# Two moves in a graph-and-LSTM kernel: the first layer between the high parts on ScalarE, and two low parts behind the biases on VectorE

## The diff under test

ScalarE's order in a block was: high parts of columns 0 to 7, first layer, high parts 8 to 13. It becomes: high parts 0 to 4, first layer, high parts 5 to 13. VectorE's order was: low parts 6 and 7, two gate biases, one-hots of columns 8 to 11. It becomes: two gate biases, the one-hots, low parts 6 and 7. No operation is added or removed, and TensorE's and GpSimd's programs stay as they are.

```diff
@@ scalar, one(i, tiles, layers, gates)
-                some(0, 8)
+                some(0, 5)
                 if layers:
                     first_layer(i)
-                some(8, 14)
+                some(5, 14)
                 if layers:
                     e.wait_ge(s_var, i)
@@ vector, one(i, tiles, layers, gates)
                     e.tensor_tensor(h1T.low[:, :, :], between_T[:, :, :], h1T.high[:, :, :].bitcast(F32),
                                     ALU.subtract).then_inc(s_h1_low, 1)
-                lows(6, 8)
                 if gates:
                     gate_biases(i - 2, 0)
                     gate_biases(i - 2, 1)
                 hots(8, 12)
+                lows(6, 8)
                 if layers:
                     e.wait_ge(s_late, i)
```

## The program it belongs to

```python
x = x + gnn(layernorm(x))      # x: 6250 x 512, 100000 edges sorted by dst
x = x + lstm(layernorm(x))     # 6250 steps in sequence, four gates of 512

def gnn(x):
    agg = segment_sum(x[src], dst, num_segments=6250)
    h = relu((x + agg) @ W1 + b1)
    return relu(h @ W2 + b2)
```

## Where the time went without the edit

| | |
|---|---|
| median of 3 runs | 2719.39 us (2719.36 to 2723.95) |
| profiled execution, its own time | 2723.95 us |
| its span | 2722.3 us |
| mean granted TensorE clock | 0.973 |
| TensorE matmul busy | 2512.6 us, 92% |
| VectorE busy | 2156.8 us, 79% |
| ScalarE busy | 1570.2 us, 58% |
| GpSimd busy | 1035.9 us, 38% |

### One profiled run, no edit

The page is one execution under the profiler, slowest core; times in us unless marked ns, Lnnn a source line. Parts: engine busy times, 40 slices in busy tenths (PEclk is TensorE's granted clock), DMA queues, the critical chain, the costliest instruction groups (busy, mean ns, idle before and its releaser), DMA issues. The chain is left out here.

```text
span 2722.3 us, 47579 instructions
## 1 busy us (share of the span) xinstructions
PE 2512.6 (92%) x10762; PEld 1847.9 (68%) x10763; DVE 2156.8 (79%) x5752; ACT 1570.2 (58%) x3984; POOL 1035.9 (38%) x1010
## 2 busy tenths in 40 slices
PE   6987999999999989999959989999997999989996
PEld 4774887788888878877746656666665655556554
DVE  5846898888888878888848887777776777778886
ACT  4644555555555555555426655666664777757775
POOL 0307777777777767777530000000000000023332
PEclk9997999999999999999979999999998999999999
DMA  8547898888888878888756656777776566489995
GB/s 240 154 120 233 272 275 251 257 271 270 271 271 272 271 229 273 271 250 260 224 166 194 190 142 211 240 239 239 238 238 190 166 166 170 131 227 253 251 253 139
DMA packets 196506, 611.09 MB, mean 224 GB/s; under 512 B 41822, under 2 KB 51038, under 8 KB 166698
## 3 DMA queue, kind: packets, MB, share of 16 engines
q1 hardware_dynamic: 123632, 373.23, 45.6%
q0 software_dynamic: 72816, 237.24, 31.1%
HBM read 468.71 MB, written 141.62 MB: 224 GB/s over the span
## 5 line engine op out<-in xcount | busy, mean ns | idle before, releaser
L1491 PE MATMUL acc<-W_high,state 128*125 128x512 f32 x3008 | 922.5, 411 | 62.5 <-DVE state L1789 46.8
L801 POOL DMA_INDIRECT kept<-ln_table,kept x800 | 852.7, 1066 | 329.4 <-issue 215.9
L1491 PEld LDWEIGHTS acc<-W_high,state 128*125 128x125 f32 x3008 | 537.9, 187 | 233.2 <-ACT acc L1420 65.4
L836 ACT ACTIVATE high<-kept 128x512 fp32r<-128x512 f32 x800 | 457.7, 627 | 197.3 <-DMA kept<-ln_table,kept 145.1
L994 DVE TENSOR_TENSOR low_part<-kept,high 128x512 fp32r<-128x512 f32 x800 | 521.6, 691 | 28.8 <-ACT high L836 22.7
L1326 POOL TENSOR_TENSOR out<-h,lx 125x512 f32<-125x512 f32 x50 | 64.6, 1291 | 1118.1 <-DVE h L1814 1118.1
L884 PE MATMUL agg<-high,onehot 128*125 128x512 f32 x800 | 331.5, 414 | 20.5 <-DVE low_part L994 20.4
L884 PE MATMUL agg<-low_part,onehot 128*125 128x512 f32 x800 | 320.4, 401 | 0.0
L1491 PE MATMUL acc<-W_low,state 128*125 128x512 f32 x800 | 316.0, 395 | 0.0
L904 PE MATMUL gps<-Wx_high,zT_high 128*125 128x512 f32 x800 | 219.1, 395 | 0.8 <-ACT zT_high L871 0.8
L904 PE MATMUL gps<-Wx_low,zT_high 128*125 128x512 f32 x800 | 218.1, 394 | 0.0
(11 more groups left out here) (230 smaller groups left out, 4018.8 us busy)
## 6 DMA issues: line engine op xcount, KB each, us to landing
xg<-total_rows SPq DMA_DIRECT2D x100, 896.0 KB
xg<-gate_rows SPq DMA_DIRECT2D x88, 896.0 KB
gate_rows<-gout SPq DMA_DIRECT2D x200, 224.0 KB
total_rows<-total SPq DMA_DIRECT2D x50, 896.0 KB
kept<-ln_table,kept POOLq DMA_INDIRECT x800, 5.3
lx<-x_rows POOLq DMA_DIRECT2D x50, 250.0 KB, 7.3
out_dram<-out POOLq DMA_DIRECT2D x50, 250.0 KB, 2.9
held<-in_x_dram SPq DMA_DIRECT2D x25, 448.0 KB
```

The lines of the kernel that those rows point to most:

```text
L801: e.indirect_dma_start(out=rows[j % RING][:, :], out_offset=None, in_=table[:, :], in_offset=bass.IndirectOffsetOnAxis(ap=ends[:, b, j, 0: ...
L836: e.activation(high[j % PARTS][:, :], rows[j % RING][:, :], ACT.Copy).then_inc(s_high, 1)
L1491: m = e.matmul(acc[n][0:L, :], stationary[:, k, :], weights[:, k, n // 2, n % 2].rearrange("p s c -> p (s c)"), start=begins, stop=(k == K ...
```

## On the chip

The edit cost 0.57% of the run time.

The kernel with both moves took 2736.89 us (median of 4 runs, 2735.42 to 2739.93) against 2721.67 us before (4 runs). The ratio is 1.0057, 95% interval 1.0041 to 1.0073: slower by 15.2 us. Its profiled execution has a span of 2734.0 us.

What follows compares the result with a forecast made beforehand. The prediction took TensorE to bound the graph stage. Its terms: 2719 us before, plus 54 of stall (49 x 1.1), minus 13 given back, gave 2760 us, range 2740 to 2780.

Steps and rivals of the forecast that it cites:

- The stall of column 6: Graph stage, TensorE: low parts 6 and 7 done near 811.4 and 812.1, so column 6's load waits about 1.0 us.
- The size of the stall, 1.1 us a block: TensorE, each graph block: about 1.0 us for column 6 plus about 0.1 for column 7; 49 x 1.1 = 54 us.
- The stall in each block, and no second one: Graph blocks: stall repeats in all 49, anchored to hin_turned; normalisation starts about 1.4 us later without a second stall.
- Casting after column 4 starts the first layer no sooner: ScalarE, graph block: idle 2.70 us after column 7's high part until hin_turned arrives, so it gains little.
- The amount given back: TensorE's waits, graph stage: up to 14 us for the first layer and a few others, together taken as 13 us.

## Afterwards

### Why the forecast had the direction right and the size wrong

The main cause of the measured outcome: the two moves together make TensorE wait for VectorE's low parts of columns 6 and 7, about 0.94 us in every block (steady blocks went from 22.22 to 23.16 us), some 46 us in all, and some 31 us come back because nine long blocks, of 23.0 to 28.7 us, that followed from extra columns shrink to ordinary ones, as GpSimd's gathers run further ahead of TensorE (14.6 us in a steady block instead of 6.9). The difference is the 15 us that was measured. Where the extra columns were left out, the moves cost 46.7 us (2687.4 to 2734.1 us), so both halves stand by themselves.

1. **The stall of column 6: right in mechanism.** The forecast had low parts 6 and 7 done too late, because high part 5 moved behind the first layer and the biases and one-hots ahead of them, and column 6's load about 1.0 us late. It came 0.93 us later than its neighbours' spacing puts it. ScalarE's move alone left 22.33 us a block and VectorE's alone 22.22, so the stall needs both. Low part 7 was done 1.95 us ahead of its load before; the moves take 1.18 and 1.88 us of that, and the pair takes more than there is.

2. **The size of the stall, 1.1 us a block: somewhat too large.** It put 0.1 us for column 7 on top of column 6's 1.0. Column 7's load did wait once more, 0.31 us, and came 1.07 us late. But TensorE loads weights ahead of the matmuls that use them: in the kernel before a load starts 0.23 us before its matmul, and the late ones start together with theirs. What was left from the next loads on was 0.94 us. At 49 blocks that is 8 us of the miss (54 forecast, 46 measured).

3. **The stall in each block, and no second one: right.** All steady blocks show it. The forecast said that the later start of the normalisation would not show; the normalised rows were ready 1.15 us before TensorE turned them, against 1.34 in the kernel before, and it did not wait for them.

4. **"Casting after column 4 starts the first layer no sooner": true in a steady block only.** There ScalarE was idle 2.70 us before the first layer in the kernel before. In the block after an extra column high part 7 waited for its gathered rows, and the first layer began 4.6 us after TensorE began to turn the block's sum, instead of 0.9. With ScalarE's move alone the kernel was faster, 2702.1 us against 2721.1. That is not because the first layer stepped round late rows: after the first extra column no row was late in that kernel. Its gather of column 7 was issued 13.7 us ahead of the turn in a steady block, where it was 6.9 us before, and in the block after the first extra column it was still 8.1 us ahead, against 0.6.

5. **The amount given back: the step that failed most.** It was taken as 13 us: up to the 14.0 us that TensorE waited for the first layer, and a few of its other waits. It was some 31 us. Over the 48 blocks TensorE's waits for the first layer do come to 13.8 us. But it also waited 4.0 us for the block's sum and 1.7 for an extra column's low part, and the list of waits holds only the time in which TensorE stood still. After the wait of 3.36 us at 442.5 to 445.8 us, its granted clock was 0.50 for 3.3 us, at the lower of its two levels, 1.2 GHz, and that price, 1.65 us, stands in no wait. The Trainium skill names two states of the array's clock in "TensorE: Matmul & The Clock Gate", Part 1, and puts the lower one after idleness; the trace agrees, with 1.00 in the blocks on either side and 0.50 inside. The same happened in five other places of the 48 blocks; all six together cost about 10 us. In the kernel after, none of this is left: over the same blocks only the waits of columns 6 and 7 stand in the list, and the granted clock is 1.00 throughout.

The two mis-sized terms were 8 us too high and 18 us too low, and the kernel before took 2721.7 and not 2719 us; that makes the 23 us between forecast and measurement.

A comparison of block lengths would have shown it all at once: the 48 blocks took 1102.0 us where 48 times 22.22 is 1066.6. Of those 35.4 us only 3.3 are the work of the extra columns (seven times 0.47). The other 32 were there to be had back by a kernel whose gathers run further ahead. ScalarE's reordering did that, and so did a kernel that kept ScalarE's order and only made every block 0.94 us slower (2736.3 us, with no block over 24.2 after the first). VectorE's move alone did neither: its gathers kept their 6.9 us, and its long blocks stayed.

What stays open: why ScalarE's move lets the gathers run ahead. Their lead grew by some 1.3 us in each of the early blocks, and the 0.11 us by which a block grew is too little for that; in the fifth block sixteen gathers took 21.1 us, where they took 22.2 in a steady block of the kernel before. Open too is what each move adds to the lead in the kernel with both, as either the order or the slower pace is enough for it.

### What to carry to other kernels

Two moves that each use slack on the same engine must be priced together: here one cost 0.11 us in a steady block, the other nothing, and the pair 0.94, because they drew on one lead of 1.95 us. Before a stall is multiplied by the number of blocks, lay the lengths of all blocks side by side: the blocks that are longer than the steady one are the reserve that a change can give back, and a list of waits understates it, as it leaves out the slow clock after a long wait (here about 10 us of 32). And look at the block after a disturbance and at how far ahead the gathers run when it comes, not at the steady block alone: a move that costs 0.11 us in a steady block made this kernel 19 us faster, as its gathers ran 13.7 us ahead instead of 6.9.

### What the runs showed of the hardware

One extra column disturbs far more than it computes. Its two matmuls take 0.47 us. But GpSimd loads the column's list, waits for it (4.0 us in the median from issue to landing, 3.8 to 5.3, for 1 KB), and only then issues the gather, and the next block's gathers stand behind it. The view of the list's load in the kernel before says who waited for it:

```profile
L812 POOL DMA_DIRECT2D slab_x<-edges x7: 583/591/617, 422.5 to 1298.3; - x7
...
who waited for it (us, times):
  POOL rows_x L814: 33.4, 7
```

That is 4.8 us for each of the seven, and the seven together cost the kernel 33.7 us. The Trainium skill gives, in "DMA: Bandwidth & Descriptors", Anatomy of one DMA — SWDGE (gpsimd) path, a fixed cost of about 2.0 us for a transfer of this path; the 4.0 us here, beside gathers that keep the DMA engines 0.86 busy, is twice that, and the measurement decides.

TensorE's clock bore a short stall in every block (0.94 us in 23.16, granted 1.00), and fell to 0.50 after a single one of 3.36 us, from 1.6 us behind its end.

An extra column draws on the lead of the gathers. Where the gather of column 7 was 6.9 us ahead of TensorE's turn of the block's sum when the first extra column came, and 0.6 us ahead in the next block, that next block took 27.0 us instead of 22.2. With ScalarE's move alone it was 12.4 us ahead, then 8.1, and the next block took 22.7 us.
